# Variances of attention's second pass on ScalarE, two bank pairs for alpha, and slot lookups moved

**Trace summary.** The page is one execution under the profiler, slowest core; times in us unless marked ns, Lnnn a source line. Parts: engine busy times, 40 slices in busy tenths (PEclk is TensorE's granted clock), DMA queues, the critical chain, the costliest instruction groups (busy, mean ns, idle before and its releaser), DMA issues.

```text
span 1904.4 us, 16962 instructions
## 1 busy us (share of the span) xinstructions
PE 1146.7 (60%) x3863; PEld 586.0 (31%) x3863; DVE 1296.8 (68%) x3084; ACT 946.1 (50%) x2450; POOL 999.6 (52%) x1032
## 2 busy tenths in 40 slices
PE   0159888840047772799998598997999893000000
PEld 0023333310023331455554344553444451000000
DVE  8837867689879994245554345554666687778887
ACT  4726777765432222244443355563555454555664
POOL 1067766677637777777772773424544067730000
PEclk9999999975555555799999799998999897555555
DMA  9367899977844542588885377756766278999997
GB/s 358 126 194 244 290 359 361 349 244 248 276 140 147 161 162 94 170 258 263 260 260 165 88 155 173 189 159 133 145 141 134 87 237 306 374 357 351 347 346 306
DMA packets 177391, 436.12 MB, mean 229 GB/s; under 512 B 28804, under 2 KB 108810, under 8 KB 157324
## 3 DMA queue, kind: packets, MB, share of 16 engines
q1 hardware_dynamic: 109020, 229.52, 35.4%
q0 software_dynamic: 44800, 100.49, 21.0%
q10 hardware_dynamic: 23472, 105.03, 15.2%
HBM read 257.16 MB, written 182.32 MB: 231 GB/s over the span
## 4 chain that ended last, share of the span: by engine, by line
PE 35%; DVE 21%; DMA 17%; POOL 11%; issue 8%; ACT 6%; SPq 1%; ACTq 0%; POOLq 0%; DVEq 0%
DMA arena<-x 12%; PE ps L1245 12%; PE ps L1258 12%; POOL x L1123 4%; PE ps L1235 4%; DVE arena L1508 3%; POOL slot L678 3%; DVE arena L1491 3%; ACT arena L820 3%; DVE stat L781 3%; PE ps L1422 2%; POOL arena L1198 2%; DVE arena L778 2%; PE ps L1274 2%; POOL arena L1216 1%
## 5 line engine op out<-in xcount | busy, mean ns | idle before, releaser
L1330 DVE TENSOR_TENSOR_SCAN arena<-arena,ps 128x512 f32<-128x512 f32 x150 | 190.7, 1276 | 273.5 <-PE ps L1245 242.0
L1216 POOL DMA_INDIRECT arena<-agg,slot x200 | 188.9, 945 | 205.7 <-PE ps L1235 109.8
L835 POOL DMA_INDIRECT arena<-x,idx x200 | 189.7, 948 | 172.2 <-DVE idx L601 91.0
L1258 PE MATMUL ps<-arena 128*128 128x512 f32 x600 | 273.8, 600 | 8.9 <-ACT arena L1300 8.9
L1245 PE MATMUL ps<-arena 128*128 128x512 f32 x600 | 276.0, 603 | 5.0 <-DVE arena L1330 5.0
L1522 ACT ACTIVATE arena<-arena 128x256 f32<-128x256 f32 x391 | 156.5, 401 | 141.4 <-DVE arena L1491 141.4
L1198 POOL DMA_INDIRECT arena<-x,idx x200 | 189.1, 946 | 62.0 <-issue 59.1
L820 ACT ACTIVATE arena<-arena,shift,inv 128x256 f32<-128x256 f32 (+1 forms) x311 | 156.1, 587 | 51.6 <-DVE shift L812 34.8
L1334 DVE TENSOR_TENSOR ps<-arena,ps 128x512 f32<-128x512 f32 x150 | 103.9, 695 | 104.8 <-PE ps L1258 104.8
L1087 PE MATMUL ps<-arena,head_of 8*128 8x512 f32 x100 | 93.7, 1088 | 124.6 <-DVE arena L1042 88.0
L1459 POOL DMA_INDIRECT x<-big,idx x100 | 121.1, 1211 | 87.6 <-DVE big L1449 55.1
(11 more groups left out here) (211 smaller groups left out, 2190.5 us busy)
## 6 DMA issues: line engine op xcount, KB each, us to landing
arena<-x SPq DMA_DIRECT2D x39, 1280.0 KB, 7.9
out<-arena SPq DMA_DIRECT2D x39, 1280.0 KB, 5.4
arena<-x ACTq DMA_DIRECT2D x31, 1280.0 KB, 10.5
x<-arena ACTq DMA_DIRECT2D x31, 1280.0 KB, 6.4
agg<-arena SPq DMA_DIRECT2D x50, 512.0 KB, 4.2
arena<-not_same SPq DMA_DIRECT2D x75, 256.0 KB, 4.9
arena<-last_of SPq DMA_DIRECT2D x75, 256.0 KB, 6.1
x_dst<-arena SPq DMA_DIRECT2D x25, 512.0 KB, 3.8
```

The source lines that it names most:

```text
L835: pl.indirect_dma_start(rows_in[:, par, a, g, :], None, x[:, :], bass.IndirectOffsetOnAxis(ap=idx[:, k, t * G + g:t * G + g + 1], axis=0)) ...
L1216: pl.indirect_dma_start(conv_in[:, b, 1, g, :], None, agg_dram[l - 1][:, :], bass.IndirectOffsetOnAxis(ap=slot[:, t * G + g:t * G + g + 1] ...
L1258: m = pe.matmul(near_bank[j], thp[:, l, 1, k, j * P:(j + 1) * P], near_t[:, par, k, :], start=(k == 0), stop=(k == 1))
L1330: v.tensor_tensor_scan(runmax[:, par, j, :], mask[:, tl % 2, :], far_bank[j], initial, ALU.add, ALU.max).then_inc(s_conv_scan, 1)
```

**Starting point.**

| what | before |
|---|---|
| median of 3 runs | 1903.24 us (1900.97 to 1904.25) |
| the profiled execution: time, span | 1906.59 us, 1904.4 us |
| PE busy | 1146.7 us (60%) |
| DVE busy | 1296.8 us (68%) |
| ACT busy | 946.1 us (50%) |
| POOL busy | 999.6 us (52%) |
| first and last multiply by alpha (start of the second pass's main step) | 539.6 and 726.5 us |
| last scatter into `x1` starts | 755.99 us |
| granted PE clock, 540 to 760 us / 800 to 1000 us | 0.50 / 1.00 |
| DVE busy, 640 to 660 us | 18.82 of 20 us |

**Computes.**

```python
# attention (8 heads of 32)
h = x @ W
e = leaky_relu(a_src[src] + a_dst[dst], 0.2)
alpha = segment_softmax(e, dst)
out = segment_sum(h[src] * alpha, dst) + bias
x = layernorm(x + relu(out))                      # per row, over 256 features
# three convolution layers, y = x at first
e = relu((y[dst] - y[src]) @ theta.T + y[src] @ phi.T)
agg = segment_max(e, src)
y = relu(batchnorm(agg))                          # over all nodes
out = layernorm(x + y)
```

**Change tried.** In the second pass the mean and variance of a row no longer come from bn_stats and bn_aggr on VectorE. The add of the residual is split into four instructions that also give the row sums; VectorE scales these to a negative mean, and ScalarE squares each row with that bias and sums it. The finish of a tile comes three steps behind its sums instead of two, and ScalarE's normalising two behind its standard deviations instead of one. The alphas take turns in two pairs of PSUM banks (4, 5 and 6, 7) where they had one; the turned rows have one pair (0, 1) where they had two. The two small tiles of the finish move from bank 7 to bank 2. The lookups: 44 ahead of the pass, none in it, 56 in the second layer (four a tile in its first two tiles, then three a tile), with two semaphores.

```diff
-        recip1_ps = bank[7][:, 48:48 + G]
-        offset1_ps = bank[7][:, 64:64 + G]
+        recip1_ps = bank[2][:, 0:G]
+        offset1_ps = bank[2][:, 16:16 + G]
...
-        al_ps = ps[:, 4:6, :]
+        al_ps = [ps[:, 4 + 2 * b:6 + 2 * b, :] for b in range(2)]
...
-        SLOTS_SOFT = 5
-        SLOTS_X1 = 12
-        SLOTS_EARLY = SLOTS_SOFT + SLOTS_X1
+        SLOTS_EARLY = 11
+        SLOTS_STEPS = 7
...
-            for c in range(SLOTS_SOFT * G):
+            for c in range(SLOTS_EARLY * G):
                 slot_lookup(pl, c, s_slot_got)
...
         def msg_load(sp, t):
...
-                sp.wait_ge(s_x1_sum, t - MR + 1)
+                sp.wait_ge(s_x1_sum, G * (t - MR + 1))
...
             def sums(t):
...
-                v.tensor_tensor(al_ps, al_ps, h_big[:, t, :, :], ALU.mult).then_inc(s_msg, 1)
+                v.tensor_tensor(al_ps[par], al_ps[par], h_big[:, t, :, :], ALU.mult).then_inc(s_msg, 1)
...
             def rows(t):
                 par = t % 2
                 v.wait_ge(s_num_turned, t + 1)
-                v.scalar_tensor_tensor(x1_big[:, t, :, :], ps[:, 2 * par:2 * par + 2, :].rearrange("p b (s f) -> p (b s) f", f=D), 0.0,
-                                       xd[:, t % MR, :, :], ALU.max, ALU.add).then_inc(s_x1_sum, 1)
-                v.wait_ge(s_x1_sum, t + 1)
+                if t > 1:
+                    v.wait_ge(s_x1_squares, G * (t - 1))
                 for n in range(G):
-                    m = v.bn_stats(stat1[:, par, n, :], x1_big[:, t, n, :])
-                m.then_inc(s_x1_stat, 1)
-                v.wait_ge(s_x1_stat, t + 1)
-                if t > 1:
-                    v.wait_ge(s_x1_std, t - 1)
-                for n in range(G):
-                    m = v.bn_aggr(mv1[:, par, n, :], stat1[:, par, n, :])
-                m.then_inc(s_x1_mv, 1)
+                    v.scalar_tensor_tensor(x1_big[:, t, n, :], bank[n // 2][:, (n % 2) * D:(n % 2 + 1) * D], 0.0, xd[:, t % MR, n, :],
+                                           ALU.max, ALU.add, accum_out=sum1[:, par, n:n + 1]).then_inc(s_x1_sum, 1)
+                v.wait_ge(s_x1_sum, G * (t + 1))
+                v.tensor_scalar(mean1[:, par, :], sum1[:, par, :], -1.0 / (D * ROOT), None, ALU.mult).then_inc(s_x1_mean, 1)
...
             def finish(t):
...
-                v.scalar_tensor_tensor(d, mv1[:, par, :, 1], EPS, near, ALU.add, ALU.mult).then_inc(s_x1_newton, 1)
-                v.scalar_tensor_tensor(off, mv1[:, par, :, 0], -1.0, near, ALU.mult, ALU.mult).then_inc(s_x1_newton, 1)
+                v.scalar_tensor_tensor(d, var1[:, par, :], EPS, near, ALU.add, ALU.mult).then_inc(s_x1_newton, 1)
+                v.scalar_tensor_tensor(off, mean1[:, par, :], float(ROOT), near, ALU.mult, ALU.mult).then_inc(s_x1_newton, 1)
...
-            in_steps([(2, finish), (0, sums), (1, rows)], NS)
+            in_steps([(3, finish), (0, sums), (1, rows)], NS)
...
             def alphas(t):
                 pe.wait_ge(s_al_in[t % MR], 16 * (t // MR + 1))
-                if t:
-                    pe.wait_ge(s_num, 2 * t)
+                if t == 1:
+                    pe.wait_ge(s_pre_shift, 2 * (PG + 1))
+                if t > 1:
+                    pe.wait_ge(s_num, 2 * (t - 1))
                 for j in range(2):
-                    pe.matmul(al_ps[:, j, :], head_of[:, j, :], al[:, t % MR, :], start=True, stop=True).then_inc(s_al, 1)
+                    pe.matmul(al_ps[t % 2][:, j, :], head_of[:, j, :], al[:, t % MR, :], start=True, stop=True).then_inc(s_al, 1)
 
             def turn(t):
...
-                if t > 1:
-                    pe.wait_ge(s_x1_sum, t - 1)
+                if t:
+                    pe.wait_ge(s_x1_sum, G * t)
                 for g in range(G):
                     for j in range(2):
-                        m = pe.transpose(bank[2 * par + g // 2][:, (g % 2) * D + j * P:(g % 2) * D + (j + 1) * P],
+                        m = pe.transpose(bank[g // 2][:, (g % 2) * D + j * P:(g % 2) * D + (j + 1) * P],
                                          num[:, par, j, g * P:(g + 1) * P], ident[:, :])
...
         def msg_act(a):
             def stds(t):
...
-                a.activation(std1[:, par, :], mv1[:, par, :, 1], ACT.Sqrt, bias=eps_b[:, :]).then_inc(s_x1_std, 1)
+                for n in range(G):
+                    a.activation(sq1[:, n, :], x1_big[:, t, n, :], ACT.Square, scale=1.0 / ROOT, bias=mean1[:, par, n:n + 1],
+                                 accum_out=var1[:, par, n:n + 1]).then_inc(s_x1_squares, 1)
+                a.wait_ge(s_x1_squares, G * (t + 1))
+                a.activation(std1[:, par, :], var1[:, par, :], ACT.Sqrt, bias=eps_b[:, :]).then_inc(s_x1_std, 1)
...
-            in_steps([(0, stds), (1, normed)], NS)
+            in_steps([(0, stds), (2, normed)], NS)
 
         def x1_pool(pl):
...
-                if t < 2 * SLOTS_X1:
-                    for c in range(2 * t, 2 * t + 2):
-                        slot_lookup(pl, SLOTS_SOFT * G + c, s_slot_got)
...
         def later_pool(pl, l):
...
-                if l == 1 and SLOTS_EARLY + t < NS:
-                    for c in range(G):
-                        slot_lookup(pl, (SLOTS_EARLY + t) * G + c, s_slot_late)
-                if l == 1 and t == SLOTS_EARLY:
-                    pl.wait_ge(s_slot_late, 16 * G * (NS - SLOTS_EARLY))
+                if l == 1:
+                    for k in range(2):
+                        if t == SLOTS_EARLY + k * SLOTS_STEPS:
+                            pl.wait_ge(s_slot_late[k], 16 * G * SLOTS_STEPS)
+                    for c in range(3 * t + min(t, 2), min(3 * t + min(t, 1) + 4, G * (NS - SLOTS_EARLY))):
+                        slot_lookup(pl, SLOTS_EARLY * G + c, s_slot_late[c // (G * SLOTS_STEPS)])
```

More of the change, by code:

```diff
@@ L136, in gnn @@
         s_slot_got = sem("slot_got")
-        s_slot_late = sem("slot_late")
+        s_slot_late = [sem("slot_late_0"), sem("slot_late_1")]
         s_rbias = sem("rbias")
@@ L180, in gnn @@
         s_x1_sum = sem("x1_sum")
-        s_x1_stat = sem("x1_stat")
-        s_x1_mv = sem("x1_mv")
+        s_x1_mean = sem("x1_mean")
+        s_x1_squares = sem("x1_squares")
         s_x1_std = sem("x1_std")
@@ L285, in gnn @@
         num = part_of(8192, 2048).rearrange("p (b j q) -> p b j q", b=2, j=2)
-        stat1 = sb("stat1", [P, 2, G, 6])
-        mv1 = sb("mv1", [P, 2, G, 2])
+        sum1 = sb("sum1", [P, 2, G])
+        mean1 = sb("mean1", [P, 2, G])
+        var1 = sb("var1", [P, 2, G])
+        sq1 = part_of(1536, G * D).rearrange("p (g f) -> p g f", g=G)
         std1 = sb("std1", [P, 2, G])
@@ L1041, in sums @@
                 for j in range(2):
-                    v.tensor_tensor_scan(num[:, par, j, :], same_b[:, b, :], al_ps[:, j, :],
+                    v.tensor_tensor_scan(num[:, par, j, :], same_b[:, b, :], al_ps[par][:, j, :],
                                          num[:, 1 - par, j, SUP - 1:SUP] if t else 0.0, ALU.mult, ALU.add).then_inc(s_num, 1)
@@ L1066, in finish @@
                     v.wait_ge(s_x1_normed, t - 1)
+                if t:
+                    v.wait_ge(s_x1_shift, 2 * t)
                 v.reciprocal(near, std1[:, par, :]).then_inc(s_x1_newton, 1)
                 v.wait_ge(s_x1_newton, 4 * t + 1)
-                v.scalar_tensor_tensor(d, mv1[:, par, :, 1], EPS, near, ALU.add, ALU.mult).then_inc(s_x1_newton, 1)
-                v.scalar_tensor_tensor(off, mv1[:, par, :, 0], -1.0, near, ALU.mult, ALU.mult).then_inc(s_x1_newton, 1)
+                v.scalar_tensor_tensor(d, var1[:, par, :], EPS, near, ALU.add, ALU.mult).then_inc(s_x1_newton, 1)
+                v.scalar_tensor_tensor(off, mean1[:, par, :], float(ROOT), near, ALU.mult, ALU.mult).then_inc(s_x1_newton, 1)
                 v.wait_ge(s_x1_newton, 4 * t + 2)
@@ L1103, in stds @@
                 par = t % 2
-                a.wait_ge(s_x1_mv, t + 1)
+                a.wait_ge(s_x1_mean, t + 1)
                 if t > 1:
                     a.wait_ge(s_x1_newton, 4 * (t - 1))
-                a.activation(std1[:, par, :], mv1[:, par, :, 1], ACT.Sqrt, bias=eps_b[:, :]).then_inc(s_x1_std, 1)
+                for n in range(G):
[3 more added lines that the diff above has]
+                a.activation(std1[:, par, :], var1[:, par, :], ACT.Sqrt, bias=eps_b[:, :]).then_inc(s_x1_std, 1)
             def normed(t):
@@ L1221, in conv_pe @@
                 pe.wait_ge(s_phi, L)
-                pe.wait_ge(s_x1_sum, NS)
+                pe.wait_ge(s_x1_sum, G * NS)
             def turn(t):
```

**After the run.** The edit saved 2.5% of the run time.

| | before | after |
|---|---|---|
| median | 1902.44 us (1900.97 to 1904.25, 4 runs) | 1859.05 us (1858.29 to 1859.50, 4 runs) |
| ratio after / before | | 0.9751 (95% interval 0.9734 to 0.9767) |
| the profiled execution: time, span | 1906.59, 1904.4 us | 1859.5, 1857.8 us |
| busy DVE / ACT | 1296.8 / 946.1 us | 1264.9 / 997.7 us |
| busy PE / POOL | 1146.7 / 999.6 us | 1146.6 / 998.6 us |

A forecast was written before the change was run, and what follows sets the result against it. The second pass was taken as bound twice, by VectorE (7.79 us a tile) and GpSimd (six calls, 7.8 us), with PE not the limit. Sum: 1903 - 46 (pass) + 2 = 1859 us, range 1845 to 1879.

The forecast's parts named there:

- VectorE goes from 7.79 to 6.1 to 6.3 us a tile: Second pass, VectorE: 3.05 us of rows and most likely a 0.36 us wait go, 1.75 us come in.
- the adds 0.38 us each and all rows 1.75: Second pass, VectorE: four quarter-size adds with a sum, 0.38 us each, and a small scaling, 1.75 us together.
- The wait for the square root goes: Second pass, VectorE: a 0.36 us wait a tile most likely disappears, since the finish comes a step later.
- Two pairs of banks just give PE room: Second pass, PE: a tile's turn and alphas, 5.7 us at half clock, just fit behind two pairs of banks.
- ScalarE stays under the period at 4.8 us: Second pass, ScalarE: some 2.4 us of squares a tile added, to about 4.8, still under the 6.1 to 6.3 period.
- GpSimd has four calls a tile and starts near 571: Second pass, GpSimd: 5.2 us a tile from about 571; 24 more lookups ahead take 31 us, 24 in its wait.
- The last tile ends on VectorE near 695, the last scatter comes at 708 to 712, 46 us earlier: End of second pass: last scatter about 46 us earlier than 755.99, and all that follows moves along.
- The second layer costs 0, between 8 us less and 10 more: Second layer: 24 more lookups cost GpSimd 30 us; seven calls, 8.74 us, nearly match PE; first eight tiles get quicker.
- The strongest way to the other side: Late second-layer gathers, PE clock at half there, pass gain mostly eaten: about 1925 us; chance of slower 0.04.
- the chain of turn and adds: Second pass, within the slower case: the new chain of turn and adds eats most of the pass's gain.

The follow-up runs named there:

- the seven kernels: Before, after, lookups moved alone (0.9954), pass alone (1.0007); after with one alpha bank pair (0.9982), bn_stats back on VectorE (0.9912), earlier lags (1.0043).
- the short lags: Kernel after with VectorE's finish two steps behind the sums and ScalarE's normalising one behind the standard deviations, as before: 1913.31 us, ratio 1.0043.

**Why the prediction was right.**

The main cause: GpSimd's queue and VectorE ran in parallel at almost the same pace in the second pass (7.78 and 7.79 us a tile), and the change shortened both (to 6.16 us, and to four calls of 1.29 us), so the pass's last scatter came 41.7 us earlier and all behind it moved along. Moving the lookups alone gave 0.46% (1898.03 against 1905.79 us), the change to the pass alone nothing (ratio 1.0007), both together 2.49%. The parts do not add up.

- *VectorE goes from 7.79 to 6.1 to 6.3 us a tile, the adds 0.38 us each and all rows 1.75.* Right for most of the pass: 6.16 us over its last fourteen steps. The mean over all of them is 5.98, under the range, since the first step took 3.5 us and the next nine 5.9 to 6.1. The adds start about 0.34 us apart, and the rows took 1.59 us with the scaling. The Trainium skill, page "VectorE: DVE Perf Modes", section on the TRN2 errata, gives 120 cycles plus one per element at 0.96 GHz for a VectorE instruction that reads PSUM; an estimate by that is 0.39 us for 256 elements and 1.19 for 1024. The trace nearly agrees in the durations (0.40 to 0.42 and 1.20 us). Back to back the four overlap, and splitting the wide add cost about 0.2 us (1.43 from 638.67 to the end of the last at 640.10, against 1.20).
- *The wait for the square root goes, since the finish comes a step later.* Right, and more hung on it than that 0.36 us: with the lags of before put back, the wait became 2.47 us and the kernel slower than before (1913.31 us). The later finish is what lets ScalarE have the variances.
- *Two pairs of banks just give PE room.* Right, and stated too weakly. With one pair put back the kernel took 1902.72 us, ratio 0.9982, so nearly the whole gain hangs on the second pair: without it VectorE waits 1.67 us a tile for the alphas. Before, VectorE had waited for the alphas once in the pass (4.0 us, at its start): its own longer rows had covered them.
- *ScalarE stays under the period at 4.8 us.* Right: it idles 1.79 us of 6.16, so 4.4 us of it are work.
- *GpSimd has four calls a tile and starts near 571.* Right: 570.6, and in the middle of the pass it then waits for rows, 1.31 us a tile.
- *The last tile ends on VectorE near 695, the last scatter comes at 708 to 712, 46 us earlier.* The mechanism was right, the size was off: the last scatter started at 714.33, 41.7 us earlier. The mis-sized term is the end of the pipeline. The last multiply came at 684.3, even sooner than 24 periods of 6.1 to 6.3 us from 540 (686 to 691, an estimate), but the last scatter came 30.0 us after it. With the later finish and normalising this distance was 29.1 to 30.0 us in three kernels whose GpSimd queue had no backlog; with the earlier ones it was 23.9 us (the lookups moved alone) and 24.9 us (the lags of before put back). So the later lags cost 5 to 6 us at the end of the pass. What lies in that distance: ScalarE normalises the 22nd tile only behind the squares of the 24th, to 694.24, and from 695.00 sixteen scatters of 1.29 us stand in GpSimd's queue. VectorE's last finish, held up 3.4 us by ScalarE, ended at 699.4 and not near 695, but the queue was full by then, so this delayed nothing.
- *The second layer costs 0, between 8 us less and 10 more.* The sum put it in as 2 us, for which the prediction has no reason; with its own 0 it gives 1857. The profiled executions show 3.2 us less (259.6 against 262.9). The pace was forecast rightly: seven calls take 8.74 us a tile, and PE is busy 49.3 of 50 us beside them. But this is no slack. GpSimd's queue has no wait of its own from 999 to 1178, and the chain of waits runs in it until 1140. What the layer's gain is due to stays open: over the seven kernels, one profiled execution each, it took 256.3 to 262.9 us, and with one and the same schedule of lookups 262.9 (before) and 259.7 (the pass changed alone). In each of the seven one wait for a mask (`last_of`) stands in the chain, from 8.9 to 19.5 us. No cost of the 24 further lookups shows there (the five kernels with 56 lookups took 256.3 to 259.6 us); that they gain is not shown.
- *The strongest way to the other side: the PE clock falls to half in the second layer.* It did not come: the granted clock was 1.00 (2.4 GHz) from 1050 to 1150 us, with PE busy 49.3 of 50 us. It stood at 0.76 on average in the 50 us before, in which PE was busy 30.65 us. The price of 1925 us was also too low for the case described: 25 tiles at 13 us instead of 8.6 to 10 are 75 to 110 us more, which is 1934 us or more even with the pass's gain kept whole. The Trainium skill, page "TensorE: Matmul & The Clock Gate", part 1, says that the throttled state is the default and that activity releases it; these rows agree. In the pass, though, the clock stayed at 0.50 (1.2 GHz) with PE busy 136.5 of the 160 us from 540 to 700. There they differ, and the measurement decides. The other half of that case, that the chain of turn and adds eats the pass's gain, did not come either: with two pairs of banks VectorE waited for PE 1.7 us in the whole pass.

The sum came out at 1859.05 us against 1859 forecast, and that it is so close is luck. In the traces the pass gave 4.3 us less than forecast and all that follows 6.9 us more (4.9 gained where 2 lost were put in). The 2.6 us that remain are within what the profiled execution of before lies above its median (1906.59 against 1902.44 us).

**What to carry to other kernels.**

When two queues keep the same pace, look for it before you cost a change: a queue with no wait of its own but the gap between calls, beside an engine that is busy 94% of its period. Then shorten both or neither: here the lookups moved alone gave 8 us and the pass changed alone 0, both together 43. Work that is moved out of one such pair can make the next one: in the second layer GpSimd's seven calls now run at 8.74 us a tile beside a PE that is busy 49.3 of 50 us. When work leaves the engine that sets the pace, ask what that work had covered (here PE's alphas, needing a second pair of banks, and ScalarE's answer, needing a step more of lag). Price the lag at the end of the pipeline too, where it cost 5 to 6 us here.

**What the runs showed of the hardware.**

A four-column VectorE instruction (128x4, the scaling of the sums) took 0.42 us in the median tile of the kernel after and 0.17 us in the kernel with the lookups left in the pass, with the same code on VectorE. It took 0.17 us as well with one pair of banks, and 0.41 with the short lags. In the kernel after the reciprocal behind it took 0.33 to 0.39 us in the tiles where the scaling took 0.37 to 0.42, and 0.18 to 0.19 in the others. The mean period differs with it, 5.98 against 5.86 us. What holds these small instructions up in one kernel and not in the other was not tried.

A mask of 256 KB, read from HBM into all partitions, kept VectorE waiting four times late in the second layer of the kernel after, 13.09 us at the longest. That one stands in the chain of waits (start, us, what):

```profile
1166.29 0.98 ACT arena L1321 x2
...
1168.25 19.53 DMA arena<-last_of
1187.86 1.29 DVE arena L1332
```

The longest such piece of the chain was 17.2 us before, 16.6 with the lookups moved alone, 14.9 with the short lags, and 8.9 to 9.4 in the other three. In each kernel it comes after the lookups have ended, when GpSimd issues nothing but gathers and the layer catches up; whether the gathers delay the mask was not tried.
